# Graph layer: earlier one-hots and root product later at the start, three more picked tiles, a fp16 product ahead of each closing product, and GpSimd in the last steps

### Which function is being tuned?

```python
def layer(x, src, dst, edge_attr, W1, b1, W2, b2, root, bias, ln_w, ln_b):   # 3125 nodes x 16, 100000 edges x 8
    h = relu(layernorm_without_weights(x))
    hid = silu(edge_attr @ W1 + b1)                      # 100000 x 64
    We = (hid @ W2 + b2).reshape(-1, 16, 16)
    msg = einsum('ei,eio->eo', h[src], We)
    summed = segment_sum(msg, dst, 3125)                 # dst is sorted
    out = summed / maximum(count(dst), 1)[:, None] + h @ root + bias
    return x + silu(layernorm(out, ln_w, ln_b) + h)
```

### What does the change do?

It has four parts. At the start, the orders of SyncE, ScalarE, TensorE and DVE are changed: the indices of batch 2 are loaded once the first one-hot is made, ScalarE makes its half of batch 1's one-hot ahead of the second hidden layer, the root product and its eviction go into batch 0's first slot, and DVE's `spans()` goes behind the picks of batch 1. The last three batches pick 10 tiles in place of 9, and gather 6 in place of 7. A fp16 product of 208 columns stands ahead of each of the 26 closing products. GpSimd takes over the first half's last four elementwise steps. Besides, both products of batch 48 are in slot 2 (they were in slots 1 and 3).

```diff
--- before.py
+++ after.py
@@ -43,7 +43,7 @@
     return SPANS[r]
 
 
-PICKS_OF = {2: (11, 11), 3: (11, 10), 4: (10, 10), 5: (10, 10), 6: (10, 10), 7: (10, 10), 8: (10, 9), 9: (9, 9), 10: (9, 9), 11: (9, 9)}
+PICKS_OF = {2: (11, 11), 3: (11, 10), 4: (10, 10), 5: (10, 10), 6: (10, 10), 7: (10, 10), 8: (10, 9), 9: (9, 9), 10: (9, 9), 11: (10, 10)}
 PICKS = [PICKS_OF[span_of(n // PER_ROUND)][n % PER_ROUND] for n in range(NB)]
 PICK_ROW = max(PICKS) * P
 PER_PICK_BANK = 2
@@ -280,6 +280,10 @@
         s_pre = sem("s_pre")
         s_act = sem("s_act")
         s_fin = sem("s_fin")
+        s_inv = sem("s_inv")
+        s_low = sem("s_low")
+        s_pre_low = sem("s_pre_low")
+        s_fin_low = sem("s_fin_low")
         s_out = sem("s_out")
 
         def product(n):
@@ -354,12 +358,13 @@
             sp.wait_ge(s_row, 1)
             load_picks(1)
             load_features(1)
-            sp.wait_ge(s_rel, 2)
+            sp.wait_ge(s_hots, 2)
             load_picks(2)
             for c in range(2, EAB):
                 load_features(c)
+            load_picks(PIXB)
+            sp.wait_ge(s_spanw, 2)
             sp.dma_start(more_table.rearrange("(r k) -> r k", k=HALF), span_more[:, :]).then_inc(s_spand, 16)
-            load_picks(PIXB)
             sp.wait_ge(s_spand, 16)
             sp.dma_start(mores[:, :], more_table.rearrange("(a k) -> a k", a=1)).then_inc(s_span, 16)
             for n in range(PIXB, NB):
@@ -374,7 +379,10 @@
             sp.wait_ge(s_table, 32)
             sp.wait_ge(s_span, 16)
             for i, part in enumerate(PARTS):
-                sp.wait_ge(s_fin, 1 + i)
+                if i == 0:
+                    sp.wait_ge(s_fin_low, 1)
+                else:
+                    sp.wait_ge(s_fin, 1)
                 sp.dma_start(out[:, part, :], cen[:, part, :]).then_inc(s_out, 16)
             sp.wait_ge(s_out, 16 * len(PARTS))
 
@@ -402,6 +410,19 @@
                         out=mx[:, n % MXB * TB + t, :], out_offset=None, in_=x_table,
                         in_offset=bass.IndirectOffsetOnAxis(ap=src_sb[:, at:at + 1], axis=0)).then_inc(s_gath[n % MXB], 16)
 
+            low = PARTS[0]
+            pool.wait_ge(s_inv, 1)
+            nc.gpsimd.tensor_tensor(cen[:, low, :], cen[:, low, :],
+                                    stat[:, 2, low].rearrange("p (w a) -> p w a", a=1).to_broadcast([P, HIGHS, C]),
+                                    ALU.mult).then_inc(s_low, 1)
+            pool.wait_ge(s_low, 1)
+            nc.gpsimd.tensor_tensor(cen[:, low, :], cen[:, low, :], row_params[:, 1:2, :].to_broadcast([P, HIGHS, C]),
+                                    ALU.mult).then_inc(s_low, 1)
+            pool.wait_ge(s_low, 2)
+            nc.gpsimd.tensor_tensor(cen[:, low, :], cen[:, low, :], xh_b[:, low, :], ALU.add).then_inc(s_pre_low, 1)
+            pool.wait_ge(s_act, 1)
+            nc.gpsimd.tensor_tensor(cen[:, low, :], sq[:, low, :], x_in[:, low, :], ALU.add).then_inc(s_fin_low, 1)
+
         def evacuated(eng, n):
 
             eng.wait_ge(s_ev, SUM_AT[n + 1])
@@ -473,26 +494,24 @@
                                      scale=-1.0 / SCALE).then_inc(s_hots1, 1)
 
             hidden(0)
-            act.dma_start(dst_sb[:, :], dst_edge).then_inc(s_dst, 16)
             act.wait_ge(s_xT, CH)
             full = WINS * C // P
             rest = WINS * C - full * P
             nc.scalar.activation(xT[:, 0:full, :], pT[:, 0:full * P].rearrange("p (k n) -> p k n", n=P), ACT.Copy)
             nc.scalar.activation(xT[0:rest, full, :], pT[0:rest, full * P:(full + 1) * P], ACT.Copy).then_inc(s_xTc, 1)
+            act.wait_ge(s_row, 1)
+            act.dma_start(dst_sb[:, :], dst_edge).then_inc(s_dst, 16)
             act.dma_start(root_diag[:, :], root_rows).then_inc(s_rootd, 16)
             act.wait_ge(s_small, 2)
+            distances(1)
+            hots(1)
             hidden(1)
             for k, part in enumerate((slice(0, FIRST), slice(FIRST, NT))):
                 act.wait_ge(s_rel, k + 1)
                 nc.scalar.activation(nodes[:, part], base[k][0:1, :], ACT.Copy).then_inc(s_nodes, 1)
-            distances(1)
-            hots(1)
             act.dma_start(w2_cols[:, :, :], w2_rows).then_inc(s_w2, 16)
             act.dma_start(row_params[:, :, :], rows).then_inc(s_par, 16)
             act.dma_start(close[:, :], close_rows).then_inc(s_par, 16)
-            act.wait_ge(s_root, CH)
-            nc.scalar.activation(root_part[:, :, :], pT[:, 0:WINS * C].rearrange("p (w c) -> p w c", c=C),
-                                 ACT.Copy).then_inc(s_rootc, 1)
             distances(2)
             hots(2)
             nc.scalar.activation(acc[1][:, :], one[:, :].to_broadcast([P, ACC]), ACT.Copy, scale=0.0).then_inc(s_zero, 1)
@@ -504,7 +523,11 @@
                     if n + 2 < NB:
                         if j == 0:
                             hidden(n + 2)
-                    if n == 0 and j == 2:
+                    if n == 0 and j == 0:
+                        act.wait_ge(s_root, CH)
+                        nc.scalar.activation(root_part[:, :, :], pT[:, 0:WINS * C].rearrange("p (w c) -> p w c", c=C),
+                                             ACT.Copy).then_inc(s_rootc, 1)
+                    if n == 0 and j == 4:
                         act.wait_ge(s_total, 1)
                         nc.scalar.activation(totals[:, :], zps[0:1, 0:NH], ACT.Copy).then_inc(s_totals, 1)
                     if n + 3 < NB:
@@ -527,7 +550,10 @@
             act.wait_ge(s_warm, 3)
             nc.scalar.activation(warm[:, 0:1], one[:, :], ACT.Silu).then_inc(s_warm, 1)
             for i, part in enumerate(PARTS):
-                act.wait_ge(s_pre, 1 + i)
+                if i == 0:
+                    act.wait_ge(s_pre_low, 1)
+                else:
+                    act.wait_ge(s_pre, 1)
                 nc.scalar.activation(sq[:, part, :], cen[:, part, :], ACT.Silu).then_inc(s_act, 1)
 
         @block.tensor
@@ -675,10 +701,6 @@
                     hidden(1)
             for j in range(len(pick_banks(1))):
                 pick(1, j)
-            pe.wait_ge(s_xTc, 1)
-            pe.wait_ge(s_rootd, 16)
-            for k in range(CH):
-                root(k)
             for n in range(NB):
                 if n == NB - 1:
                     messages(NR - 2)
@@ -688,7 +710,12 @@
                             hidden(n + 2)
                     if n + AHEAD < NB:
                         pick(n + AHEAD, j)
-                    if n == 0 and j == 1:
+                    if n == 0 and j == 0:
+                        pe.wait_ge(s_xTc, 1)
+                        pe.wait_ge(s_rootd, 16)
+                        for k in range(CH):
+                            root(k)
+                    if n == 0 and j == 3:
                         pe.wait_ge(s_rootc, 1)
                         pe.wait_ge(s_spanw, 3)
                         nc.tensor.matmul(zps[0:1, 0:NH], span_total[:, :], ident[0:NH, 0:NH], start=True, stop=True).then_inc(s_total, 1)
@@ -713,6 +740,7 @@
                     if i == 0:
                         pe.wait_ge(s_all, [LOW * (h + 1) <= stop for stop in PIECES[1:]].index(True) + 1)
                     node = LOW * h + LOW0 * i
+                    nc.tensor.matmul(sums[1][0:COL, 0:C * HIGHS], count_col[:, :], pick_hi[:, 0, :, :], start=True, stop=True)
                     last = nc.tensor.matmul(closed[i][:, h, :], acc[0][:, node:node + P], close[:, :],
                                             start=True, stop=True)
                 last.then_inc(s_closed, 1)
@@ -931,7 +959,6 @@
             nc.vector.tensor_copy(iota[:, :], iota_i[:, :]).then_inc(s_iotaf, 1)
             hots(0)
             select(0, 0)
-            spans()
             dve.wait_ge(s_iotaf, 1)
             dve.wait_ge(s_dst, 16)
             dve.wait_ge(s_base, 1)
@@ -943,12 +970,17 @@
                 if j == 1:
                     dve.wait_ge(s_base, 2)
                     nc.vector.tensor_tensor(rel[:, FIRST:NT], dst_sb[:, FIRST:NT], base[1], ALU.subtract).then_inc(s_rel, 1)
-            hots(1)
+                if j == 2:
+                    hots(1)
             for j in range(len(pick_banks(1))):
                 select(1, j)
-            products(0, 0)
-            hots(2)
-            products(0, 1)
+                if j == 1:
+                    products(0, 0)
+                if j == 2:
+                    products(0, 1)
+                if j == 3:
+                    spans()
+                    hots(2)
 
             def folds_in(n):
 
@@ -971,7 +1003,7 @@
                         one_hots(n + 1)
                     if n + AHEAD < NB:
                         select(n + AHEAD, j)
-                    for a, at in enumerate((1, 3)):
+                    for a, at in enumerate((1, 3) if n < NB - 2 else (2, 2)):
                         if n + 1 < NB and j == at:
                             products(n + 1, a)
```

(18 more changed lines are left out.)

### Where does the old version spend its time?

How to read it: one execution, slowest core, us unless ns; L and a number is a source line. 1 busy time by engine, 2 the same in 40 slices (tenths; PEclk the granted TensorE clock), 3 DMA queues, 4 the chain that set the end, 5 groups by cost and what they waited for, 6 DMA issues and landing times.

```text
span 468.0 us, 13617 instructions
## 1 busy us (share of the span) xinstructions
PE 435.9 (93%) x4875; PEld 386.7 (83%) x4875; DVE 372.1 (80%) x1302; ACT 285.6 (61%) x371; POOL 320.4 (68%) x310
## 2 busy tenths in 40 slices
PE   2477999999999999999999999999999999999892
PEld 2356999999999999899988988989989889897582
DVE  6554767988888988898788788879788788787786
ACT  5036675676675776767666766656667666564412
POOL 1577777777777777777777777787787787872000
PEclk9988999999999999999999999999999999999995
DMA  4646444344453343434342343233233323000000
GB/s 146 189 129 171 123 109 123 93 121 118 93 133 106 90 134 79 128 74 126 77 109 80 82 106 75 75 98 75 70 88 84 58 58 59 6 7 4 2 2 18
DMA packets 28489, 41.15 MB, mean 88 GB/s; under 512 B 7769, under 2 KB 13892, under 8 KB 28410
## 3 DMA queue, kind: packets, MB, share of 16 engines
q1 hardware_dynamic: 17668, 36.69, 26.4%
q0 software_dynamic: 9568, 2.47, 6.9%
q10 hardware_dynamic: 1174, 0.96, 0.8%
HBM read 39.40 MB, written 0.69 MB: 86 GB/s over the span
## 4 chain that ended last, share of the span: by engine, by line
PE 86%; DVE 7%; issue 3%; DMA 2%; DVEq 1%; SPq 0%; ACT 0%
PE picked L572 39%; PE sums L593 27%; PE hps L552 11%; PE zps L614 7%; DVE acc L874 2%; DMA pix<-pick_table 2%; PE picked L716 1%; DVE acc L1002 1%; DVEq L866 1%; DMA prod<-pick_src 1%; PE sums L673 0%; DVE prod L850 0%; DVE hot L810 0%; DVE mx L823 0%; PE hps L716 0%
## 5 line engine op out<-in xcount | busy, mean ns | idle before, releaser
L401 POOL DMA_INDIRECT mx<-x_table,src_sb x299 | 319.2, 1067 | 103.9 <-issue 89.0
L572 PE MATMUL picked<-pick_hi,hot 128*128 128x208 f16 x970 | 195.9, 257 | 12.1 <-DVE hot L814 6.8
L572 PE MATMUL picked<-pick_lo,hot 128*128 128x208 f16 x970 | 195.3, 256 | 0.0
L593 PE MATMUL sums<-prod,hid 128*65 128x32 f32 (+9 forms) x1568 | 179.8, 252 | 0.2
L823 DVE TENSOR_REDUCE mx<-picked 128x32 f32<-128x416 f32 (+1 forms) x254 | 143.8, 567 | 38.2 <-PE picked L572 35.6
L593 PEld LDWEIGHTS sums<-prod,hid 128*65 128x65 f32 x1568 | 151.6, 138 | 4.1 <-issue 1.8
L444 ACT ACTIVATE s_sb<-sums 65x480 f32<-65x480 f32 (+6 forms) x180 | 95.5, 538 | 79.8 <-PE sums L593 77.0
L874 DVE TENSOR_TENSOR acc<-z_sb,acc 128x2 f32 (+9 forms) x784 | 109.8, 165 | 25.9 <-issue 7.5
L572 PEld LDWEIGHTS picked<-pick_hi,hot 128*128 128x128 f16 x970 | 97.1, 100 | 36.3 <-issue 34.3
L572 PEld LDWEIGHTS picked<-pick_lo,hot 128*128 128x128 f16 x970 | 96.0, 99 | 2.0 <-issue 0.3
L850 DVE TENSOR_TENSOR prod<-mx,within 128x256 f32<-128x256 f32 (+9 forms) x98 | 93.9, 958 | 0.0
(11 more groups left out here) (95 smaller groups left out, 94.4 us busy)
## 6 DMA issues: line engine op xcount, KB each, us to landing
pix<-pick_table SPq DMA_DIRECT2D x26, 320.0 KB
pix<-pick_table SPq DMA_DIRECT2D x26, 287.5 KB
mx<-x_table,src_sb POOLq DMA_INDIRECT x299
pix<-pick_table SPq DMA_DIRECT2D x14, 288.0 KB
pix<-pick_table SPq DMA_DIRECT2D x14, 258.8 KB
ea<-edge_t SPq DMA_DIRECT2D x48, 66.0 KB
pix<-pick_table SPq DMA_DIRECT2D x9, 352.0 KB
pix<-pick_table SPq DMA_DIRECT2D x9, 316.2 KB
```

The costliest lines, as they stand in the source:

```text
L401: pool.indirect_dma_start(out=mx[:, n % MXB * TB + t, :], out_offset=None, in_=x_table, in_offset=bass.IndirectOffsetOnAxis(ap=src_sb[:, a ...
L572: last = nc.tensor.matmul(to, hot[n % HOTB][:, c, at:at + P], part[:, c, :, :], start=(c == 0 and part is pick_hi), stop=(c == 1 and part ...
L593: last = nc.tensor.matmul(sums[g % SUMB][0:HX, (t - first) * cols:(t - first + 1) * cols], hid[:, n % HB * TB + t, :], product(n)[:, t, :, ...
```

### How fast was the old version?

| what | value |
|---|---|
| time, median of three runs | 470.36 us (469.04 to 470.9) |
| the profiled execution, its span | 470.36 us, 468.0 us |
| PE, DVE, ACT, POOL busy | 435.9, 372.1, 285.6, 320.4 us |
| POOL gathers | x299, mean 1067 ns, then 0.30 us to the next |
| 31 to 46 us: PE busy, granted clock | 10.89 of 15.00 us, 0.77 |
| 46 to 240 us: PE busy, granted clock, gathers | 194.00 of 194.00 us, 1.00, x149 |
| 240 to 420 us: PE busy, granted clock, gathers | 179.42 of 180.00 us, 1.00, x124 |
| 442 to 454, 454 to 460 us: granted clock | 1.00, 0.63 |
| closing products (two matmuls each): first half, second half | x26 in 3.48 us, x26 in 4.84 us |

### What was predicted before the run?

The prediction took TensorE to bound the kernel from 46 to 442 us. It summed 5.5 (start) - 1.1 (picks) + 0.4 (products) + 0.6 (last steps) = 5.4 us gained, giving 465.0 us, range 462.0 to 468.2.

### Did it help?

New time over old: 1.0142, so slower.

The changed kernel took 476.99 us (median of four runs, 475.88 to 477.66) against 470.42 us: the ratio is 1.0142, with a 95% interval of 1.012 to 1.0163. It is slower, by 6.6 us or 1.4%. The profiled executions have spans of 473.9 and 468.0 us, 5.9 us apart.

The account below looks back on a forecast made before the run.

Parts of the forecast that it names:

- the added products: Closing stretch: the fp16 products ahead of the closing products were counted as 0.4 us gained.
- way to the other side: Late batches: gathers already pin them, nothing of the start arrives, extra picks and products paid in full, 472 us; slower 0.03.
- The start: First batches: removing two TensorE idle times and half clock saves 8 us; DVE's one-hot keeps 1 us, leaving 7 us.
- The cap by the gathers: Middle: GpSimd's gathers can't start earlier; smallest slack about 5.5 us around batch 45, so 5.5 of 7 us arrive.
- The three more picked tiles: Last three batches: three more picked tiles cost 12 matmuls of 0.09 us, 1.1 us.
- The last steps on GpSimd: End: without the low half's steps DVE's second reciprocal starts sooner, with the Silu table as next limit; 0.6 us gained.

### Why was the prediction wrong?

It forecast 465.0 us, faster, with a range of 462.0 to 468.2; the kernel took 476.99 us and is slower by 6.6 us.

**Main cause.** The fp16 products ahead of the closing products cost 10.9 us: without them the changed kernel took 466.12 us, and with them alone added the kernel before rose from 469.49 to 480.75 us. And it is their place that costs: with thirteen in a row ahead of each half, the same 26 products, the changed kernel took 466.52 us. They added 2.6 us to the closing stretch there, interleaved 10.1 us.

In the interleaved order a product stands between two closing pairs (a pair is the two fp32 matmuls of one window). A product of even 26 columns lengthened the step by 0.19 us at full and 0.24 us at half clock, and the other 182 columns added 0.08 and 0.16 us. Where closing pairs stand alone, their weights are loaded without a gap, beside the matmuls; between two pairs a product takes this overlap away: the next fp32 weights start to load 0.28 us after it (447.72 against 447.44, at half clock), and so its columns are paid too.

Why the load waits isn't shown. The Trainium skill, "TensorE: Matmul & The Clock Gate", Part 3, under "The mechanism", says that a weight load overlaps running matmuls only when it goes to other rows of the array. The closing stretch would agree, as both kinds of weights fill all 128 rows. The middle of the same kernel doesn't: the fp32 load at 100.94 us starts together with the fp16 product ahead of it, also on all 128 rows, and closing pairs alone overlap their loads as well. The measurement decides, so neither the rows nor the change of number type alone is the reason. A difference that is left is the width of the weights: 128 and 65 columns in the middle, 32 and 128 by turns in the closing stretch, where all 52 loads after such a change started 0.18 us or more after the matmul ahead of them. But the width alone isn't the reason either, since at 11.02 us fp32 weights 32 columns wide load beside a matmul with weights 128 wide. So what makes the load wait stays open; a product with weights 128 columns wide in the same place wasn't run.

**The step that failed.** The prediction counted 0.4 us gained for the added products. It gave no working for it: it set the second half of the closing products (4.84 us, at a clock of 0.63) against the first (3.5 us), so that at most 1.3 us could be won back from the clock, and it put no price on the products or on what they do to the weight loads. The closing stretch became 11.8 us longer, and no clock was won: it fell in every kernel, 2.4 to 4.6 us after the stretch began, with and without products (4.5 us without and 4.6 us with them in the kernel before; 2.4 us both ways in the changed one). The prediction's way to the other side had the "extra picks and products paid in full" at 472 us, 1.6 us above the kernel before. It named the right place, but with 1.1 us for the picks it left the products about 0.5 us, a twentieth of what they cost.

**The start was mis-sized the safe way.** The prediction read 8 us lost at the start, in two idle times of TensorE and the half clock after them, and let DVE's one-hot keep 1 us of it (measured 1.33 us), which left 7. TensorE was 9.3 us ahead at batch 1. The 2.1 us more come from the first indices, which land 2.4 us earlier; the moved load of `dst_sb` was in the change and not weighed, and whether it is the reason is open.

**The cap by the gathers was wrong.** The prediction let only 5.5 of 7 us through, because gathers can't come earlier. DVE does wait for them now, 7.8 us in all, but its products are made ahead of the sums, and TensorE kept its lead: 9.3 us at 41 us, 9.4 us at 388 us, still 8.4 us at the messages at 426 us. The slack was measured to DVE's product, when it should have been measured to TensorE's sum.

**The three more picked tiles** were forecast at 1.1 us. The lead fell by 0.9 us from 41 us to 426 us, all of it in the last batches, where they are. A term that wasn't foreseen: DVE's folds ended 7.1 us ahead where TensorE was 8.4 ahead. The two products of batch 48, now in one slot, stand ahead of those folds; which part they have in the 1.3 us wasn't isolated.

**An earlier fall of the clock** took most of 1.7 us of the closing stretch even without the products (11.2 against 9.5 us). Filling the 1.79 us in which TensorE sat idle ahead of the last warming products left the time at 476.12 us, and the clock fell after 3.1 us, still sooner than the 4.5 us of the kernel before. So the idle time isn't all of it. Each of these is read from one profile of its kernel; why the clock falls at 2.4 us in one kernel and at 4.5 us in the other is open.

**The last steps on GpSimd** were forecast at 0.6 us gained. On DVE they did gain 0.5 us (5.9 in place of 6.5 us to its last addition), but the program then went on for 3.8 in place of 2.1 us: 1.2 us lost in all. With the steps back on DVE the end came 2.1 us after the addition again, in a kernel that took 465.01 us. Most of the added 1.7 us is GpSimd's DRAIN, the record with which it ends the program: it ended 3.8 us after GpSimd's last addition, and 1.4 us after SyncE was done with the stores. In the kernel before it ended 4.1 us after the last gather, at 429.2 us, where nothing waited for it. The other 0.3 us is the last store, which lands 2.0 in place of 1.7 us after DVE's addition.

Taken together by the profiles: 7.1 us gained to the last fold, 10.1 us lost to the products, 1.7 us to the closing stretch's earlier half clock and 1.2 us to the end make +5.9 us, the difference of the spans. All but the products came to about 4 us gained by the profiles, and 3.4 us by the times (466.12 against 469.49 us).

### What carries over to other kernels?

A filler matmul costs more than its columns where it keeps the next weights from being loaded beside it. Look in the trace, where it is to go, whether the weight-load engine runs without a gap, and in a run with the filler whether the next load starts with it or waits for it. If it waits, put fillers in a block ahead of the stretch, or leave them out. Slack against an engine that works ahead is measured to the instruction that ends up waiting on the critical engine, not to the one that reads the data first. When steps move to another engine, compare how long the program goes on after the last of them, and look when that engine's DRAIN ends: here GpSimd's last instruction would have to end some 4 us before the program does, to cost nothing.

### What did the runs show of the hardware?

- Weight loads of all 128 rows ran beside matmuls in the middle of the kernel, also from fp16 to fp32 (100.94 us, 128 and then 65 columns wide). In the closing stretch of the changed kernel, at each of the 52 changes between fp16 weights 32 columns wide and fp32 weights 128 wide, the load started 0.18 us or more after the matmul ahead of it.
- GpSimd's DRAIN ended 3.8 us after its last addition in the changed kernel (469.79 to 473.6 us), and 4.1 us after its last gather in the kernel before (425.10 to 429.2 us). The five kernels with these steps on GpSimd ended 3.8 us after DVE's last addition, the three without 2.1 us.
- TensorE's clock fell from 1.00 to 0.50 while the engine was busy without a pause: in the changed kernel from 446.2 us on, with TensorE busy 2.00 of every 2.00 us from 444 to 464 us. All that it had done since 443.88 were fp32 matmuls of 17 columns and fp16 ones of 208. Thirteen products of 208 columns in a row didn't stop it from falling (448.5 us, 3.8 us after the first of them).
- DVE's last addition took 0.63 us in every kernel in which GpSimd added at the same time (GpSimd 469.17 to 469.79, DVE 469.39 to 470.02 in the changed one) and 0.38 us without. The Trainium skill, "SBUF — State Buffer", under "Who interferes with whom", says that a DVE instruction with two inputs in SBUF contends with a GpSimd instruction that reads SBUF; the trace agrees.
